# A transformer layer's attention: the causal mask moved from TensorE to GpSimd, and VectorE's key sums moved from a PSUM bank to an SBUF copy

## The chip, the cores and the metric

One core of a Trainium2 chip. The time is device microseconds (us) from the first to the last work of one execution; the median over runs is what counts. Engines by their names in the profile: PE is TensorE (PEld its weight loads), DVE is VectorE, ACT is ScalarE, POOL is GpSimd, SP is SyncE, whose queue issues most DMAs.

## The reference, cut to what matters

The layer is: modulated layer norm, attention with cross-head mixing, residual, layer norm, a mixture of 8 experts with a shared one, residual. There are 2 sequences of 512 rows, 256 channels, 16 heads of 16. All is fp32. The part that the change touches:

```python
logits = einsum('bnth,bnsh->bnts', q, k)
logits = cross_head_proj(logits, pre_...)      # adds terms of rank 2 over heads, and scalings
logits = where(tril, logits, finfo.min)
probs = softmax(logits)
probs = cross_head_proj(probs, post_...)       # h_k = einsum('bnts,bsin->btsi', probs, post_kw1), ...
o = einsum('bnts,bnsh->bnth', probs, v)
```

The key-side part of the second mixing needs, for each of 2 ranks, a sum over all heads of the transposed probabilities, each head weighted by a factor of the key row: the key sums.

## The kernel before, in words

Every engine has one instruction stream written out by hand, with semaphores between them. For each of the two sequences (`b`) there is a loop of pairs: 8 pairs of heads (`q`), and in a pair 4 tiles of 128 query rows (`t`), so 32 steps `u = 4 q + t`. `j` is the head within the pair. At tile `t` only the `t + 1` key tiles at or below the diagonal are computed. In the text, t0 to t3 are the steps of a pair by their `t`.

In step `u` (names as in the code):

- ACT `products(u)` (lines 628 and 630): writes the rank-1 product of HQ into the logit bank of each head, and the rank-2 product into the SBUF tile ZT; `prod_ready` counts it. It runs one step ahead of the exponentials.
- PE `logits(u)`: two matmuls of query times key (L1209), then per head 2 (t + 1) matmuls of HK with the diagonal matrices DG (L1217), each 128x128 in fp32 and so two passes, and at last, on the diagonal block, one bf16 matmul of the identity with `mask_b` (L1218), which adds 1e30 above the diagonal (logits are kept negated, so the largest value is a masked one). `logit_mm` is counted behind it.
- DVE `logits(u)` (L879): adds bank and ZT into XH in SBUF and takes the row minimum. ACT `exponentials(u)` (L641) follows, in place.
- DVE `sums_inverted(u)` (L889, a reciprocal of the row sums, counted by `rsum_ready`), one step later. POOL `sum_weights(u)` waits for that alone: w1r (L471), then the diagonal matrices RD_T (L474) that normalise. Then comes POOL `diagonals(q + 1, t)` (L463), the DG for the next pair, and at the end of the loop `value_factors` (L482) in its place.
- DVE `query_sums(u)` (L900): 4 `scalar_tensor_tensor` over XH, into Hp ("early" in the profile), both sources in SBUF.
- PE `transposes(u)` (L1229), five steps later: matmuls of XH with RD_T into banks 4 and 5. ACT `transposed(u)` (L650) copies each bank to the SBUF tile PTS (PT or "big" in the profile), double buffered by `u % 2`. PE `values(u)` (L1242) reads PTS, and DVE `key_sums(u)` (L912): 4 `scalar_tensor_tensor` into Hk ("late" in the profile), of 512, 384, 256 or 128 columns, which read the bank although they wait for the copy (`pt_ready`). `hk_added` counts them, and PE's transposes of the next step wait for it, since they write the same banks.

The order of DVE within loop round `u` is `sums_inverted(u-1)`, `logits(u)`, `key_sums(u-5)`, `query_sums(u-1)`; that of POOL is `sum_weights(u-1)`, `diagonals(q+1, t)`; that of ACT is `products(u+1)`, `transposed(u-5)`, `exponentials(u)`; that of PE is `logits(u)`, `transposes(u-5)`, `values(u-6)`. So at t0, t1, t2 and t3 of a round the key sums have 128, 512, 384 and 256 columns, and the query sums 512, 128, 256 and 384. After the 32 steps seven more rounds drain the lags. Then PE waits for all `hp_added` and `hk_added` before it goes on. On SP, the weights of experts 4 to 7 and of the shared expert are loaded once `own_mm` shows that the second sequence's last transposes are done; they land in `big`, where half of the XH and PTS buffers lie.

Of the kernel before, what the change touches and what calls it, by code (L numbers as in the profile page):

```python
# [11 lines left out]
P = 128  # L12
# [5 lines left out]
MASKED = 1e30  # L18
# [27 lines left out]
def adaln_layer(nc, x, w_qkv, w_oT, dw1, qkw, dd_w, router_w, gate_w, up_w, down_w,  # L46
# [24 lines left out]
    with ExitStack() as ctx:  # L71
# [54 lines left out]
        def spare(n):  # L126
# [115 lines left out]
        pair_ready, vw_ready = sem("pair_ready"), sem("vw_ready")  # L242
        own_T, own_mm, own_read, sums_clear, seedable, rsum_ready, w1r_ready, rd_ready, hk_added = (
            sem(n) for n in ("own_T", "own_mm", "own_read", "sums_clear", "seedable", "rsum_ready", "w1r_ready", "rd_ready", "hk_added"))
        logit_mm, logit_read, prod_ready = sem("logit_mm"), sem("logit_read"), sem("prod_ready")
        exp_done, hp_added = sem("exp_done"), sem("hp_added")
        pt_mm, pt_ready, pv_mm = sem("pt_mm"), sem("pt_ready"), sem("pv_mm")

# [94 lines left out]
        @block.sync  # L343
        def _(sp):
            sp.dma_start(c_s[:, :].rearrange("p (k b) -> p k b", k=KT),
                         cT.rearrange("(k p) b -> p k b", p=P)).then_inc(d_c, 16)
            for k in range(KT):
                sp.dma_start(wmod_s[k][:, 0:2 * D], wmod[P * k:P * (k + 1), 0:2 * D]).then_inc(d_wm, 16)
            sp.dma_start(xs[:, :, :], x.rearrange("(a p) d -> p a d", p=P)).then_inc(d_x, 16)
            sp.dma_start(wqkv_s[:, :, :], w_qkv.rearrange("(k p) n -> p k n", p=P)).then_inc(d_w, 16)  # L350
            sp.dma_start(dw1_s[:, :, :], dw1.rearrange("(k p) n -> p k n", p=P)).then_inc(d_w, 16)
            sp.dma_start(qkw_s[:, :, :], qkw.rearrange("c k m -> k c m")).then_inc(d_w, 16)
            sp.dma_start(ddw_s[:, :, :], dd_w.rearrange("(k p) n -> p k n", p=P)).then_inc(d_w, 16)
            for k in range(KT):
                sp.dma_start(wmod_s[k][:, 2 * D:], wmod[P * k:P * (k + 1), 2 * D:]).then_inc(d_w, 16)
            sp.dma_start(woT_s[:, :, :], w_oT.rearrange("(k p) n -> p k n", p=P)).then_inc(d_w, 16)
            sp.dma_start(rw_s[:, :, :], router_w.rearrange("(k p) n -> p k n", p=P)).then_inc(d_w, 16)

            sp.wait_ge(zeros_ready, 1)
            sp.dma_start(slots_in[0:NSLOT * P, :].rearrange("(a p) d -> p a d", p=P), bc(zeros, 1, NSLOT)).then_inc(d_zero, 16)  # L360

            def load_expert(base, gate, up, down, landed):
                g, d = expert_weights(base)
                sp.dma_start(g[:, :, 0:F], gate.rearrange("(k p) n -> p k n", p=P)).then_inc(landed, 16)
                sp.dma_start(g[:, :, F:2 * F], up.rearrange("(k p) n -> p k n", p=P)).then_inc(landed, 16)
                sp.dma_start(d, down.rearrange("(k p) n -> p k n", p=P)).then_inc(landed, 16)

            def load_rows(b, g, p):

                q = b * PAIRS + 2 * g + p  # L370
                after(sp, logit_read, 2 * TI * (q - 1))
                for dst, src in ((QCg, QC), (KCg, KC)):
                    sp.dma_start(dst[64 * p:64 * p + 64, :], src[64 * p:64 * p + 64, g, :]).then_inc(d_rows[p], 16)

            for b in range(B):
                sp.wait_ge(stack_act, (b + 1) * 4 * TI)
                for g in range(G):
                    for p in range(2):
                        load_rows(b, g, p)
                        e = g * 2 + p  # L380
                        if b == B - 1 and e < EARLY:
                            sp.wait_ge(hk_mm, B * 8)
                            sp.wait_ge(hk_copied, B * 8)
                            sp.wait_ge(vk_ready, NT)
                            load_expert(big[:, e * EW:(e + 1) * EW], gate_w[e], up_w[e], down_w[e], d_gu)

            sp.wait_ge(own_mm, B * G)
            for e in range(EARLY, E):
                load_expert(big[:, e * EW:(e + 1) * EW], gate_w[e], up_w[e], down_w[e], d_gu)
            load_expert(shared_s, shared_gate, shared_up, shared_down, d_shared)  # L390

            for r in range(RING):
                sp.sem_inc(d_y[r], 16)
            for j in range(NSLOT):
                sp.wait_ge(y_ready, j + 1)
                sp.dma_start(slots_out[P * j:P * (j + 1), :], slot_y[:, j % RING, :]).then_inc(d_y[j % RING], 16)
            for t in range(NT):
                sp.wait_ge(out_ready, t + 1)
                sp.dma_start(out[P * t:P * (t + 1), :], xs[:, t, :]).then_inc(d_out, 16)
            sp.wait_ge(d_out, 16 * NT)  # L400
# [3 lines left out]
        def _(pool):  # L404
# [32 lines left out]
            for b in range(B):  # L437
# [27 lines left out]
                def sum_weights(u):  # L465
# [7 lines left out]
                    after(pool, pt_mm, 2 * (U - 2 * TI) + 2)  # L473
                    pool.tensor_tensor(RD_T[q % 2][t], bc(ident[:, :], 1, 2), bc(rsum[:, t, :], 2, P), ALU.mult).then_inc(rd_ready, 1)  # L474

                def value_factors(i):

                    s, r = i // R, i % R
                    if i == 0:
                        pool.wait_ge(vk_ready, (b + 1) * TI)  # L480
                        pool.wait_ge(logit_read, 2 * ((b + 1) * STEPS - TI))
                    pool.tensor_tensor(VW[:, s, r, :].rearrange("p (n h) -> p n h", n=N), VK[:, s, :, 0, :],  # L482
                                       bc(weights_of(b * TI + s)[:, 3, 2 + r, :], 2, HD), ALU.mult).then_inc(vw_ready, 1)

                pool.wait_ge(k_ready, (b + 1) * 2 * TI)
                for s in range(TI):
                    diagonals(0, s)
                for u in range(STEPS + 1):
                    t, q = at(u)
                    if u >= 1:  # L490
                        sum_weights(u - 1)
                    if q + 1 < PAIRS:
                        diagonals(q + 1, t)
                    if STEPS - TI < u <= STEPS:
                        for i in range(2):
                            value_factors(2 * (u - STEPS + TI - 1) + i)
# [28 lines left out]
        def _(act):  # L525
# [67 lines left out]
            for b in range(B):  # L593
# [49 lines left out]
                def transposed(u):  # L643

                    s, q = at(u)
                    U = b * STEPS + u
                    after(act, pv_mm, U - 1)
                    for j in range(2):
                        act.wait_ge(pt_mm, 2 * U + j + 1)
                        act.activation(PTS[u % 2][j][:, 0:P * (TI - s)], bank[4 + j][:, 0:P * (TI - s)], ACT.Copy).then_inc(pt_ready, 1)  # L650
# [69 lines left out]
        def _(dve):  # L720
# [99 lines left out]
            for b in range(B):  # L820
# [49 lines left out]
                def logits(u):  # L870

                    t, q = at(u)
                    U = b * STEPS + u
                    for j in range(2):
                        dve.wait_ge(logit_mm, 2 * U + j + 1)
                        after(dve, pt_mm, 2 * (U - 2 * TI) + j + 1)
                        after(dve, hp_added, 2 * (U - 2 * TI) + j + 1)
                        dve.sem_inc(dve_step, 1)
                        dve.tensor_tensor_reduce(out=XH[q % 2][j][:, TRI[t]:TRI[t + 1]], in0=bank[u % 2 * 2 + j][:, 0:P * (t + 1)], in1=ZT[u % 2][j][:, 0:P * (t + 1)],  # L879
                                                 scale=1.0, scalar=3e38, op0=ALU.add, op1=ALU.min,  # L880
                                                 accum_out=rowmin[:, t, j:j + 1]).then_inc(logit_read, 1)
# [21 lines left out]
                def key_sums(u):  # L903

                    s, q = at(u)
                    U = b * STEPS + u
                    for j in range(2):
                        dve.wait_ge(pt_ready, 2 * U + j + 1)
                        after(dve, hk_added, 2 * U + j)
                        for r in range(R):  # L910
                            hk = Hk[:, r, TRK[s]:TRK[s + 1]]
                            ins = dve.scalar_tensor_tensor(hk, bank[4 + j][:, 0:P * (TI - s)], weight(b * TI + s, 3, r, 2 * q + j), hk, ALU.mult, ALU.add)  # L912
                        ins.then_inc(hk_added, 1)

                def own_outputs(g):
# [151 lines left out]
        def _(pe):  # L1067
# [74 lines left out]
            for b in range(B):  # L1142
# [56 lines left out]
                def logits(u):  # L1199
# [12 lines left out]
                    for j in range(2):  # L1212
                        bk = bank[u % 2 * 2 + j]
                        for s in range(t + 1):
                            for r in range(R):
                                off = TRK[s] + P * (t - s)
                                pe.matmul(bk[:, s * P:(s + 1) * P], HK[:, r, off:off + P], DG[:, p, s, r, j, :], start=False, stop=False, skip_group_check=True)  # L1217
                        pe.matmul(bk[:, t * P:(t + 1) * P], ident_b[:, :], mask_b[:, :], start=False, stop=True, skip_group_check=True).then_inc(logit_mm, 1)  # L1218

                def transposes(u):  # L1220

# [1 line left out]
                    U = b * STEPS + u  # L1223
                    pe.wait_ge(rd_ready, U - s + TI)
                    for j in range(2):
                        after(pe, hk_added, 2 * (U - 1) + j + 1)
                        after(pe, pt_ready, 2 * (U - 1) + j + 1)
                        for t in range(s, TI):
                            mm = pe.matmul(bank[4 + j][:, (t - s) * P:(t - s + 1) * P], XH[q % 2][j][:, TRI[t] + s * P:TRI[t] + (s + 1) * P],  # L1229
# [221 lines left out]
```

## Time and profile before

| | us |
|---|---|
| median of 3 runs | 687.72 (685.12 to 688.59) |
| the profiled execution | 682.28 |
| span in its profile | 680.5 |
| PE busy | 603.0 (89%) |
| DVE busy | 492.1 (72%) |
| ACT busy | 340.8 (50%) |
| POOL busy | 178.3 (26%) |

The span runs from the first to the last instruction. The busy shares are means over stages with different limits, so they do not tell what sets the time of a stage. The loops of pairs of the two sequences run from about 104 to 286 us and from 353 to 535 us; ahead of each lie projections, behind each the output of the attention, and from about 570 us on the experts.

### The profile page before, as it was taken

Reading aid. Unit: us, or ns where it says so; the run is one execution under the profiler, and the core shown is the slowest. Engines: PE = TensorE matmul, PEld = TensorE weight load, DVE = VectorE, ACT = ScalarE, POOL = GpSimd, SP = SyncE. Lnnn points to the kernel's source line nnn. Section 1 sums busy time; section 2 is a strip of 40 time slices with the busy share of each in tenths; the row PEclk is TensorE's granted clock in tenths of the full one; section 3 lists DMA queues with packets and bytes.
Section 4 is the critical chain, followed back from the end, with each engine's and each line's share of the span. In section 5 each row is a group of like instructions: output and inputs, shape, how many; then the busy total and the mean of one; then the engine's idle time right before and its main releaser. Section 6 shows DMA issues by size and latency. Waiting matters only on the chain.

```text
span 680.5 us, 11500 instructions
## 1 busy us (share of the span) xinstructions
PE 603.0 (89%) x3788; PEld 453.3 (67%) x3788; DVE 492.1 (72%) x1269; ACT 340.8 (50%) x879; POOL 178.3 (26%) x290
## 2 busy tenths in 40 slices
PE   3999999899999998786988999999997785979990
PEld 1787657787787876475857878777775464646650
DVE  5444973889999999755766799999999647634434
ACT  2445628776768665210638577667782211313320
POOL 1000443333343323101424333333332002351104
PEclk9899998899999999899899999999998997689995
DMA  8200010000000000000023020000000430022214
GB/s 293 82 2 0 1 32 1 16 17 17 16 2 18 16 2 1 0 1 0 17 68 98 7 63 16 18 16 11 7 2 0 131 104 0 8 94 63 77 47 132
DMA packets 20474, 25.45 MB, mean 37 GB/s; under 512 B 3296, under 2 KB 16352, under 8 KB 20416
## 3 DMA queue, kind: packets, MB, share of 16 engines
q1 hardware_dynamic: 18928, 20.66, 10.1%
q0 software_dynamic: 1488, 4.07, 2.0%
q8 instruction: 31, 0.51, 0.3%
q14 instruction: 27, 0.22, 0.1%
HBM read 14.49 MB, written 6.03 MB: 30 GB/s over the span
## 4 chain that ended last, share of the span: by engine, by line
PE 77%; DVE 11%; issue 3%; DMA 2%; ACT 2%; POOL 2%; SPq 1%; POOLq 0%; DVEq 0%; ACTq 0%
PE bank L1217 23%; PE bank L1229 10%; PE bank L1209 7%; PE bank L1242 5%; PE bank L1376 4%; PE bank L1287 3%; PE bank L1292 3%; PE bank L1180 3%; PE bank L1169 2%; PE bank L1101 2%; PE bank L1392 2%; PE bank L1158 2%; DVE late L912 2%; PE bank L1110 2%; DVE early L900 1%
## 5 line engine op out<-in xcount | busy, mean ns | idle before, releaser
L1217 PEld LDWEIGHTS bank<-DG,HK 128*128 128x128 f32 x1280 | 156.9, 196 | 29.5 <-issue 22.1
L1217 PE MATMUL bank<-DG,HK 128*128 128x128 f32 x1280 | 171.2, 287 | 0.0
L912 DVE SCALAR_TENSOR_TENSOR late<-bank,W,late 128x512 f32<-128x512 f32 (+3 forms) x256 | 129.0, 546 | 13.2 <-ACT PT L650 2.9
L471 POOL TENSOR_TENSOR w1r<-W,rsum 128x4 f32<-128x4 f32 x64 | 12.9, 202 | 243.9 <-DVE rsum L889 243.9
L463 POOL TENSOR_TENSOR DG<-ident,W 128x512 f32<-128x512 f32 x64 | 72.0, 1131 | 8.3 <-DVE big L823 8.3
L628 ACT ACTIVATE bank<-HQ,W 128x128 f32<-128x128 f32 (+3 forms) x128 | 61.8, 513 | 19.1 <-PE bank L1196 19.1
L650 ACT ACTIVATE PT<-bank 128x512 f32<-128x512 f32 (+1 forms) x64 | 31.4, 491 | 79.6 <-PE bank L1229 79.2
L900 DVE SCALAR_TENSOR_TENSOR early<-big,w1r,early 128x128 f32<-128x128 f32 (+3 forms) x128 | 66.0, 556 | 1.1
L1209 PE MATMUL bank<-KCg,QCg 32*128 32x128 f32 (+3 forms) x256 | 52.2, 482 | 7.9 <-ACT Y L630 3.6
L1209 PEld LDWEIGHTS bank<-KCg,QCg 32*128 32x128 f32 x256 | 19.7, 183 | 33.8 <-issue 33.6
L641 ACT ACTIVATE big<-big,rowmin 128x128 f32<-128x128 f32 (+3 forms) x64 | 35.2, 552 | 7.0 <-DVE rowmin L879 7.0
L1030 DVE SCALAR_TENSOR_TENSOR Y<-Y,bank 128x256 f32<-128x256 f32 x23 | 9.7, 421 | 38.6 <-ACT Y L702 38.6
L448 POOL COPY late<-big 128x256 f32<-128x256 f32 x8 | 4.7, 588 | 121.9 <-issue 63.4
L900 DVE SCALAR_TENSOR_TENSOR early<-X,w1r,early 128x128 f32<-128x128 f32 (+3 forms) x64 | 34.8, 584 | 0.0
L900 DVE SCALAR_TENSOR_TENSOR early<-late,w1r,early 128x128 f32<-128x128 f32 (+3 forms) x64 | 32.5, 549 | 1.1
L650 ACT ACTIVATE big<-bank 128x384 f32<-128x384 f32 (+1 forms) x64 | 22.9, 377 | 16.0 <-PE bank L1229 14.1
L707 ACT ACTIVATE hT<-bank 128x256 f32<-128x256 f32 x23 | 8.8, 384 | 41.5 <-PE bank L1383 41.5
L676 ACT ACTIVATE hT<-bank 128x256 f32<-128x256 f32 x8 | 3.1, 384 | 52.2 <-PE bank L1298 52.2
L630 ACT ACTIVATE X<-HQ,W 128x128 f32<-128x128 f32 (+1 forms) x64 | 28.6, 494 | 0.0
L941 DVE TENSOR_TENSOR ou<-bank,W 128x256 f32<-128x256 f32 x16 | 6.0, 420 | 30.8 <-PE bank L1292 30.8
L1218 PE MATMUL bank<-mask_b,ident_b 128*128 128x128 bf16 x128 | 28.3, 221 | 0.0
L1376 PE MATMUL bank<-big,O 128*128 x60 | 28.2, 593 | 0.0
(229 smaller groups left out, 1269.4 us busy)
## 6 DMA issues: line engine op xcount, KB each, us to landing
QCg<-QC SPq DMA_DIRECT2D x16, 128.0 KB, 2.2
KCg<-KC SPq DMA_DIRECT2D x16, 128.0 KB, 2.3
big<-in_gate_w SPq DMA_DIRECT2D x8, 256.0 KB, 3.7
big<-in_up_w SPq DMA_DIRECT2D x8, 256.0 KB, 3.9
big<-in_down_w SPq DMA_DIRECT2D x8, 256.0 KB, 5.0
slots_in<-late SPq DMA_DIRECT2D x1, 1920.0 KB, 11.9
DG<-slots_in POOLq DMA_DIRECT2D x15, 128.0 KB, 2.3
slots_out<-PT SPq DMA_DIRECT2D x15, 128.0 KB, 1.7
```

The source lines that it names most:

```text
L463: pool.tensor_tensor(DG[:, q % 2, s, :, :, :], bc(bc(ident[:, :], 1, 2), 1, R), bc(w2, 3, P), ALU.mult).then_inc(pair_ready, 1)
L628: act.activation(bank[u % 2 * 2 + j][:, 0:P * (t + 1)], HQ[:, 0, TRI[t]:TRI[t + 1]], ACT.Copy, scale=weight(b * TI + t, 0, 2, 2 * q + j))
L630: ins = act.activation(ZT[u % 2][j][:, 0:P * (t + 1)], HQ[:, 1, TRI[t]:TRI[t + 1]], ACT.Copy, scale=weight(b * TI + t, 0, 3, 2 * q + j))
L641: act.activation(x, x, ACT.Exp, bias=rowmin[:, t, j:j + 1], scale=-1.0, accum_out=rowsum[:, t, j:j + 1]).then_inc(exp_done, 1)
L650: act.activation(PTS[u % 2][j][:, 0:P * (TI - s)], bank[4 + j][:, 0:P * (TI - s)], ACT.Copy).then_inc(pt_ready, 1)
L900: ins = dve.scalar_tensor_tensor(hp, XH[q % 2][j][:, TRI[t]:TRI[t + 1]], w1r[:, t, r, j:j + 1], hp, ALU.mult, ALU.add)
L912: ins = dve.scalar_tensor_tensor(hk, bank[4 + j][:, 0:P * (TI - s)], weight(b * TI + s, 3, r, 2 * q + j), hk, ALU.mult, ALU.add)
L1209: pe.matmul(bank[u % 2 * 2 + j][:, 0:P * (t + 1)], QCg[row:row + 32, P * t:P * (t + 1)], KCg[row:row + 32, 0:P * (t + 1)], start=False, st ...
L1217: pe.matmul(bk[:, s * P:(s + 1) * P], HK[:, r, off:off + P], DG[:, p, s, r, j, :], start=False, stop=False, skip_group_check=True)
L1229: mm = pe.matmul(bank[4 + j][:, (t - s) * P:(t - s + 1) * P], XH[q % 2][j][:, TRI[t] + s * P:TRI[t] + (s + 1) * P], RD_T[q % 2][t][:, j, : ...
L1242: mm = pe.matmul(bank[6 + g % 2][col:col + 32, P * s:T], VK[:, s, 2 * q + j, :, :].rearrange("p u h -> p (u h)"), PTS[u % 2][j][:, 0:P * ( ...
L1376: mm = pe.matmul(bank[n % 2][:, :], src[:, c, :], w[:, c, :], start=(c == 0), stop=(c == KT - 1))
```

## The change

The mask matmul of PE is removed, and the last L1217 matmul closes the group. POOL gets `masked_terms(u)`: after `prod_ready`, two affine selects of 128x128, which write 1e30 above the diagonal of the diagonal block of ZT, for each head. POOL does that for step 0 ahead of the loop, and for step `u + 1` at the end of round `u`. DVE waits for `masked_ready` ahead of each logit read. The key sums read PTS in place of the bank. So PE's transposes no longer wait for `hk_added`; ACT's copies do (for the key sums of two steps before, since PTS is double buffered). SP waits for all `hp_added` and `hk_added` too, ahead of the late expert loads.

```diff
@@ sync
             sp.wait_ge(own_mm, B * G)
+            sp.wait_ge(hp_added, 2 * B * STEPS)
+            sp.wait_ge(hk_added, 2 * B * STEPS)
@@ gpsimd
+                def masked_terms(u):
+
+                    t, q = at(u)
+                    pool.wait_ge(prod_ready, b * STEPS + u + 1)
+                    for j in range(2):
+                        z = ZT[u % 2][j][:, P * t:P * (t + 1)]
+                        pool.affine_select(out=z, in_=z, compare_op=ALU.is_ge, fill=MASKED, base=0, pattern=[[-1, P]], channel_multiplier=1).then_inc(masked_ready, 1)
+
@@
                     diagonals(0, s)
+                masked_terms(0)
                 for u in range(STEPS + 1):
                     t, q = at(u)
                     if u >= 1:
                         sum_weights(u - 1)
                     if q + 1 < PAIRS:
                         diagonals(q + 1, t)
+                    if u + 1 < STEPS:
+                        masked_terms(u + 1)
@@ scalar, transposed(u)
                     after(act, pv_mm, U - 1)
+                    after(act, hk_added, 2 * (U - 1))
@@ vector, logits(u)
                         dve.wait_ge(logit_mm, 2 * U + j + 1)
+                        dve.wait_ge(masked_ready, 2 * U + j + 1)
@@ vector, key_sums(u)
-                            ins = dve.scalar_tensor_tensor(hk, bank[4 + j][:, 0:P * (TI - s)], weight(b * TI + s, 3, r, 2 * q + j), hk, ALU.mult, ALU.add)
+                            ins = dve.scalar_tensor_tensor(hk, PTS[u % 2][j][:, 0:P * (TI - s)], weight(b * TI + s, 3, r, 2 * q + j), hk, ALU.mult, ALU.add)
@@ tensor, logits(u)
-                                pe.matmul(bk[:, s * P:(s + 1) * P], HK[:, r, off:off + P], DG[:, p, s, r, j, :], start=False, stop=False, skip_group_check=True)
-                        pe.matmul(bk[:, t * P:(t + 1) * P], ident_b[:, :], mask_b[:, :], start=False, stop=True, skip_group_check=True).then_inc(logit_mm, 1)
+                                mm = pe.matmul(bk[:, s * P:(s + 1) * P], HK[:, r, off:off + P], DG[:, p, s, r, j, :], start=False, stop=(s == t and r == R - 1), skip_group_check=True)
+                        mm.then_inc(logit_mm, 1)
@@ tensor, transposes(u)
-                        after(pe, hk_added, 2 * (U - 1) + j + 1)
                         after(pe, pt_ready, 2 * (U - 1) + j + 1)
```

## Rows read from the trace of the kernel before

**Rows 1.** Chain that ended last, 208 to 231 us, shares by line.

```profile
by line: PE bank L1217 47.9%; PE bank L1229 20.4%; PE bank L1209 16.2%; PE bank L1242 11.5%; PE bank L1250 2.6%; PE bank L1218 2.2%; issue 0.3%
```

**Rows 2.** Windows: PE, PEld, DVE, ACT, POOL busy, clock, DMA share, GB/s.

```profile
208.50:229.90 21.40, 21.33 (x165) 16.72 (x165) 20.04 (x55) 15.55 (x41) 7.07 (x12) 1.00 0.06 13
...
126.60:285.80 159.20, 153.57 (x1158) 118.77 (x1156) 145.34 (x383) 105.16 (x276) 49.54 (x87) 0.99 0.04 10
```

**Rows 3.** Waits of DVE, 126.6 to 285.8 us: us in total, times, longest.

```profile
DVE big L879 <- PE bank L1218: 3.7, 6, 1.2
DVE late L879 <- PE bank L1218: 2.1, 3, 0.9
DVE late L912 <- ACT PT L650: 1.4, 2, 1.0
DVE late L912 <- DVE late L912: 0.9, 2, 0.5
DVE late L912 <- ACT big L650: 0.7, 3, 0.3
```

**Rows 4.** Timeline of PE's weight loads in steps t2 and t0: start, length.

```profile
215.03 1.42 PEld L1217 LDWEIGHTS bank<-DG,HK 128*128 128x128 f32 x12
...
216.48 0.75 PEld L1229 LDWEIGHTS bank<-RD,X 128*128 128x128 f32 x6
...
227.27 0.53 PEld L1217 LDWEIGHTS bank<-DG,HK 128*128 128x128 f32 x4
...
227.82 0.30 PEld L1229 LDWEIGHTS bank<-RD,X 128*128 128x128 f32 x2
```

**Rows 5.** Group by form: an affine select of POOL, from the start of the kernel.

```profile
L410 POOL TENSOR_SCALAR_AFFINE_SELECT ident<-ident 128x128 f32<-128x128 f32 x1 | 0.3, 288 | 0.2 <-POOL ident_b L407 0.2
```

**Rows 6.** Timeline, DVE and POOL, round u = 4, no key sums yet.

```profile
122.26 0.16 DVE L889 RECIPROCAL rsum<-rowsum 128x2 f32<-128x2 f32 x1
...
122.65 0.61 POOL L474 TENSOR_TENSOR RD<-ident,rsum 128x256 f32<-128x256 f32 x1
...
122.75 2.52 DVE L900 SCALAR_TENSOR_TENSOR early<-X,w1r,early 128x512 f32<-128x512 f32 x2
...
123.22 1.49 POOL L463 TENSOR_TENSOR DG<-ident,W 128x512 f32<-128x512 f32 x1
...
125.30 1.42 DVE L900 SCALAR_TENSOR_TENSOR early<-late,w1r,early 128x512 f32<-128x512 f32 x2
...
126.63 0.16 DVE L889 RECIPROCAL rsum<-rowsum 128x2 f32<-128x2 f32 x1
```

**Rows 7.** Timeline, DVE and POOL, steady rounds: query sums at t0, then t1.

```profile
189.58 2.85 DVE L900 SCALAR_TENSOR_TENSOR early<-big,w1r,early 128x512 f32<-128x512 f32 x4
...
212.88 0.16 DVE L889 RECIPROCAL rsum<-rowsum 128x2 f32<-128x2 f32 x1
...
213.62 2.92 DVE L912 SCALAR_TENSOR_TENSOR late<-bank,W,late 128x512 f32<-128x512 f32 x4
...
213.84 1.04 POOL L463 TENSOR_TENSOR DG<-ident,W 128x512 f32<-128x512 f32 x1
```

**Rows 8.** Timeline, the rounds at t2 and t3 that follow.

```profile
216.77 0.71 ACT L630 ACTIVATE Y<-HQ,W 128x512 f32<-128x512 f32 x1
...
218.59 1.05 POOL L463 TENSOR_TENSOR DG<-ident,W 128x512 f32<-128x512 f32 x1
...
218.65 2.38 DVE L912 SCALAR_TENSOR_TENSOR late<-bank,W,late 128x384 f32<-128x384 f32 x4
...
223.45 0.15 DVE L889 RECIPROCAL rsum<-rowsum 128x2 f32<-128x2 f32 x1
...
224.87 0.69 DVE L879 CUSTOM_DVE_ANT_0 big<-bank,Y 128x512 f32<-128x512 f32 x1 [0.67 <-PE bank L1218]
```

**Rows 9.** Timeline at the end of the second sequence's loop.

```profile
534.04 0.61 DVE L912 SCALAR_TENSOR_TENSOR late<-bank,W,late 128x128 f32<-128x128 f32 x2 [0.18 <-ACT big L650]
...
535.86 0.37 SPq L364 DMA_DIRECT2D big<-in_gate_w  x1
```

More of the change, by code:

```diff
@@ L244, in adaln_layer @@
             sem(n) for n in ("own_T", "own_mm", "own_read", "sums_clear", "seedable", "rsum_ready", "w1r_ready", "rd_ready", "hk_added"))
-        logit_mm, logit_read, prod_ready = sem("logit_mm"), sem("logit_read"), sem("prod_ready")
+        logit_mm, logit_read, prod_ready, masked_ready = sem("logit_mm"), sem("logit_read"), sem("prod_ready"), sem("masked_ready")
         exp_done, hp_added = sem("exp_done"), sem("hp_added")
```

## The prediction

> **What bounds the kernel now.** I first asked for the chain of waits in the steady part of a loop of pairs. From 208 to 231 us it is PE and nothing else: L1217, L1229, L1209 and L1242 hold over 95% of it, and 0.3% is issue [rows 1]. The windows agree: in the pair from 208.5 to 229.9 PE is busy 21.33 of 21.40 us, at a granted clock of 1.00 (the 2.4 GHz level). But look at DVE in the same row: 20.04 of 21.40 us, with ACT at 15.55 and POOL at 7.07 [rows 2]. So two engines are almost full, and a gain on PE is worth only what DVE has free. That is the list of DVE's waits. In the stretch from the first key sums to the last, 126.6 to 285.8 us, DVE waits 5.8 us for PE's logits and 3.0 us ahead of key sums, 8.8 us in all [rows 3] out of 159.2 us [rows 2]; the rest that is not busy, some 5 us, is gaps between its instructions and stays. The second sequence runs the same stretch from 375.5 to 534.7 us.
>
> **The mask matmul.** A run of 12 L1217 weight loads with one mask matmul behind it takes 1.45 us from start to the next line's start (215.03 to 216.48), and one of 4 takes 0.55 us (227.27 to 227.82) [rows 4]. Eight loads more are 0.90 us, 0.1125 each; 12 of them are 1.35 us, so the mask costs 0.10 us. There are 8 in a pair and 64 in a sequence. PE gets 0.8 us per pair, 6.4 us per sequence, if it stays the bound. In the first 4 steps it does, as DVE has no key sums yet: a gain of 0.8 us per sequence.
>
> **The affine selects.** 128 are added, and the one fp32 select of this size took 288 ns with DVE idle [rows 5], so POOL is busy 37 us more. Are they in time? At t2 POOL ends its diagonals at 218.59 + 1.05 = 219.64 us; ACT wrote the last ZT of the next step by 216.77 + 0.71 = 217.48 us; two selects end near 220.2 us, and DVE wants them after the reciprocal of 223.45 us [rows 8]. In general POOL's part of a round would end 0.96 + 1.04 + 0.58 = 2.6 us after the reciprocal, and a round lasts 21.4 / 4 = 5.35 us in the mean. As a wait they cost nothing. If POOL fell behind by more than the 2.7 us left, DVE would stand at its logits, and with it ACT's exponentials, the next reciprocal and the query and key sums queued behind. The head costs nothing either: the selects of step 0 need only ACT's first products, while DVE waits for PE's first logits.
>
> **The key sums from SBUF.** By itself this is a small gain. Four L900 of 512 columns, which read SBUF, take 2.85 us, and four L912 of 512, which read the bank, 2.92 us [rows 7]. I take 0.07 us for each of the 32 steps, 2.2 us per sequence. It is the other half of this edit that counts: L912 becomes an instruction with two SBUF sources, as L900 is. Rows 6 show what happens when such a one meets POOL. In round u = 4 no key sums stand between the logits and the query sums, so L900 starts 0.49 us after the reciprocal, under POOL's L474 and L463. The first two L900 take 2.55 us (122.75 to 125.30), the next two, with POOL idle, 1.33 us (125.30 to 126.63); and L463, elsewhere 1.04 us [rows 7], takes 1.49. Both are delayed, and DVE loses 1.22 us. Now the steady round: there L463 runs wholly under the four L912 that read the bank, L463 keeps its 1.04 us and the L912 their 2.92 [rows 7]. An instruction with one source in PSUM is not disturbed; one with two in SBUF is. The change turns the first kind into the second exactly where POOL does its work, since POOL is released by the reciprocal that stands just ahead of the logits and the key sums.
>
> The Trainium skill, page "SBUF — State Buffer", section "SBUF: two separate sides", has the rule behind this: VectorE and GpSimd share a port pair under an exclusive lock, taken by a VectorE instruction in a two-port mode or with two SBUF inputs, or by a GpSimd one; the loser blocks for the whole instruction. The trace agrees: 1.49 us is 1.04 us and the rest of a running L900. It speaks against this change. By its letter every overlap would be lost whole; that is the third rival.
>
> **The price per round.** In round u = 4 the overlap with the first L900 was 122.65 + 0.61 - 122.75 = 0.51 us of L474, and L463's own 1.04 us: 1.55 us, of which 1.22 were lost [rows 6]. So I take 0.17 us less than the overlap for each POOL instruction. L474 ends 1.00 us after the reciprocal starts, and L463 starts at 0.96. The key sums start:
> - t0: at about 0.5 us, as L900 did in rows 6: 1.22 us lost.
> - t1: at 0.74 us [rows 7]: 0.26 - 0.17 of L474 and 1.04 - 0.17 of L463, 0.96 us.
> - t2: 0.06 us after L463 [rows 8]: 0.98 - 0.17 = 0.81 us.
> - t3: without the wait of 0.67 us at 224.87 + 0.69 - 0.67 - 223.45 = 1.44 us [rows 8]; L463 still has 0.56 us: 0.39 us.
>
> Key sums run in 32 rounds, of which 27 (u = 5 to 31) have this POOL work: six at t0 and seven of each other. The last pair has no diagonals; the value factors take their place in its last three rounds, two instructions of about the same sum. So 5 x 1.22 + 0.35 + 7 x (0.96 + 0.81 + 0.39) = 21.6 us. To this come the selects, two a round in 26 rounds, each between two key sums: 52 x (0.288 - 0.17) = 6.2 us. Bounds for one: 0, if it hides in the gap between two DVE instructions, and 0.29 us, its whole length (15.1 us). I take 0.12, by the rows for the longer POOL instructions. In all 27.8 us per sequence.
>
> **Waits that move.** ACT's copies wait for the key sums two steps back. In its queue the products of the next step come first, and those need a logit read that DVE does after these key sums, so the wait is over when ACT reaches it: nothing. If it were not, the exponentials stand behind it. PE's transposes lose their wait for `hk_added`; that ends the 0.9 us and part of the 2.1 us of DVE's waits for copies [rows 3], counted below since DVE has no waits left. SP's new waits stand ahead of 15 loads; its old one let them go at 535.86 us, and the last key sums end before, at 534.65 us [rows 9]. DVE stays ahead there, as PE's and ACT's last steps follow it: nothing. The loads are not wanted before the experts, past 570 us.
>
> **The sum.** DVE becomes the bound. The stretch of 159.2 us takes 159.2 - 8.8 - 2.2 + 27.8 = 176.0 us, 16.8 more; the head gives 0.8 back. That is +16.0 us per sequence and +32.0 us in all. PE needs 159.2 - 5.4 us there and has slack. Against the profiled execution, 682.28 us, this gives 714.3 us. The median of the runs shown is 0.8% above that execution; on its scale I predict 719.7 us.
>
> **The rivals.**
> - *No blocking, PE is relieved* (the other side). It needs key sums from SBUF to run beside POOL as those from the bank do. Then DVE needs 159.2 - 8.8 - 2.2 = 148.2 us, PE's 5.4 us count whole, with 0.9 at the tail and 0.8 at the head: 7.1 per sequence, 14.2 in all, 668.1 us, or 673 on the median's scale. Rows 2 speak for it, rows 6 against. It decides where the blocking is under 4.7 us per sequence.
> - *Blocking, but no more than DVE has free.* If the blocking is near 11.8 us per sequence (8.8 + 2.2 + 0.8), the time stays at 688. It needs less than half of what rows 6 give.
> - *The whole instruction is lost each time.* By the overlaps without the 0.17: 5 x 1.55 + 0.52 + 7 x (1.30 + 0.98 + 0.56) + 15.1 = 43.3 us, 31.5 more per sequence, 745 us, 751 on the median's scale. Against it stand the 1.22 of 1.55 us in rows 6.
> - *The selects come late.* With locks against it, POOL's chain of a round grows by a key sum for each of its instructions, some 0.7 us each at 512 columns. At t1 the selects would be done 1.00 + 0.6 + 1.04 + 0.7 + 0.29 + 0.7 + 0.29 = 4.6 us after the reciprocal, and the next logit read comes after a round of near 5.35 + 0.96 - 0.07 us. It decides from a chain longer by 1.6 us; if the seven t1 and t2 rounds each lost 0.3 us beyond that, 8 us in all: 728.
> - *Half rate with two fp32 SBUF sources.* The Trainium skill, page "Vector Engine (DVE) Microarchitecture Reference", section "Points that are easy to get wrong", says that a `scalar_tensor_tensor` with two non-bf16 SBUF sources runs at half throughput. As a mechanism here it would about double the key sums, four of which take 2.92 us at 512 columns and 2.38 at 384 [rows 7, 8], so some 2.1 us in the mean of the sizes: over 60 us more in 32 rounds, 120 in all, some 840 us. L900 is of this form already, and its four take 2.85 us against 2.92 [rows 7].
>
> **How the numbers follow.** The forecast 0.78; whole loss 0.10; late selects 0.04; no blocking 0.05; blocking within the slack 0.02; half rate 0.01. The largest unknown is the select: at 0 the sum is 12.4 us lower (707), at 0.29 us 17.8 higher (738). With some 3 us for the terms of L474 and t3, the range is 704 to 740; the ends of the other cases beyond it hold about 2 in 10. About 0.5%, 3.4 us, is what a measurement can tell from no change. Faster 0.05, same 0.02, slower 0.93.
>
> **What would show it.** In the profile after, L912 by form is longer in the mean, above all at t0 to t2, and L463 rises from 1.04 us in steady rounds towards 1.3 to 1.7. DVE's waits for PE's logits are gone, the chain of a pair runs through L912 and L900, PE is busy near 20.3 of some 24 us, and a pair takes 24 us in place of 21. The selects are short, and nothing waits for them. It would be wrong if four L912 of 512 columns kept 2.9 us under POOL's work (then the first rival), or if DVE's list of waits showed the selects (then the fourth).

## The result, and the profile after

The changed kernel takes 708.13 us (median of 4 runs, 706.73 to 709.23) against 686.42 us before (median of 4 runs): 1.0313 of it, 95% interval 1.0274 to 1.0353. It is slower by 21.7 us, the other way from what its parts seem meant for. The profiled execution took 707.9 us against 682.28, 25.6 us more.

The page of the changed kernel: busy times, and the chain's shares by engine.

```profile
PE 602.5 (85%) x3660; PEld 454.4 (64%) x3660; DVE 531.9 (75%) x1269; ACT 338.7 (48%) x879; POOL 240.8 (34%) x418
...
PE 40%; DVE 37%; issue 11%; ACT 5%; POOL 3%; DMA 2%; DVEq 1%; SPq 1%; POOLq 0%; ACTq 0%
```

DVE has the same number of instructions as before and is busy 39.8 us longer. The chain of the whole execution was PE by 77%; now DVE has 37% of it. One steady pair of heads in the windows (PE, PEld, DVE, ACT, POOL busy, clock, DMA share, GB/s), and DVE's waits over the first sequence's stretch of key sums:

```profile
215.30:239.20 23.90, 20.83 (x152) 15.71 (x151) 23.31 (x56) 15.29 (x41) 11.04 (x20) 0.95 0.05 12
```

```profile
DVE late L927 <- DVE late L927: 0.9, 2, 0.5
DVE late L927 <- ACT PT L664: 0.9, 1, 0.9
DVE big L894 <- PE bank L1232: 0.7, 1, 0.7
```

The same kind of pair took 21.4 us, with PE at 21.33 and DVE at 20.04 [rows 2]. Now DVE is at 23.31 of 23.90 us, its waits have gone from 8.8 us [rows 3] to 2.5, and none of them in this stretch is for the selects. (Lines moved: L912 is L927 now, L900 is L915, L889 is L904, L879 is L894, POOL's L463, L474 are L465, L476, and L484 is the select.)

The timeline of that pair, DVE and POOL, t0 to t3:

```profile
215.26 0.16 DVE L904 RECIPROCAL rsum<-rowsum 128x2 f32<-128x2 f32 x1
...
215.75 2.53 DVE L927 SCALAR_TENSOR_TENSOR late<-big,W,late 128x128 f32<-128x128 f32 x4
...
216.23 1.09 POOL L465 TENSOR_TENSOR DG<-ident,W 128x512 f32<-128x512 f32 x1
...
217.28 0.34 POOL L484 TENSOR_SCALAR_AFFINE_SELECT hT<-hT 128x128 f32<-128x128 f32 x1
...
217.58 0.29 POOL L484 TENSOR_SCALAR_AFFINE_SELECT Y<-Y 128x128 f32<-128x128 f32 x1
...
221.72 3.86 DVE L927 SCALAR_TENSOR_TENSOR late<-PT,W,late 128x512 f32<-128x512 f32 x4
...
221.93 1.49 POOL L465 TENSOR_TENSOR DG<-ident,W 128x512 f32<-128x512 f32 x1
...
223.38 0.99 POOL L484 TENSOR_SCALAR_AFFINE_SELECT X<-X 128x128 f32<-128x128 f32 x2
...
227.64 1.04 POOL L465 TENSOR_TENSOR DG<-ident,W 128x512 f32<-128x512 f32 x1
...
227.69 3.22 DVE L927 SCALAR_TENSOR_TENSOR late<-big,W,late 128x384 f32<-128x384 f32 x4
...
234.60 2.42 DVE L927 SCALAR_TENSOR_TENSOR late<-PT,W,late 128x256 f32<-128x256 f32 x4
...
239.18 0.16 DVE L904 RECIPROCAL rsum<-rowsum 128x2 f32<-128x2 f32 x1
```

At t1 the four key sums take 3.86 us, where they took 2.92 [rows 7]; at t2 3.22 where they took 2.38 [rows 8]. POOL's diagonals took 1.04 us at t1 and now 1.49. Those 1.49 us are the same number as in rows 6, where two SBUF sources met POOL before the change. At t0 and t2 they take 1.09 and 1.04 us: there it is DVE that loses the time and POOL hardly any. The selects are longer too: in the mean of all t1 and t3 steps 0.475 us, where one with DVE idle took 0.288 [rows 5].

```profile
L484 POOL TENSOR_SCALAR_AFFINE_SELECT X<-X 128x128 f32<-128x128 f32 x64 | 29.2, 475 | 21.6 <-ACT X L643 21.5
```

The pair is 23.92 us long (215.26 to 239.18).

The ends of the stretch, in the changed kernel: first key-sum round of each sequence, and the first instruction behind the last key sum.

```profile
126.38 0.15 DVE L904 RECIPROCAL rsum<-rowsum 128x2 f32<-128x2 f32 x1
...
298.76 0.42 DVE L936 TENSOR_TENSOR O<-bank,DD 128x256 f32<-128x256 f32 x1
...
389.15 0.15 DVE L904 RECIPROCAL rsum<-rowsum 128x2 f32<-128x2 f32 x1
...
560.24 0.41 DVE L936 TENSOR_TENSOR O<-bank,DD 128x256 f32<-128x256 f32 x1
```

So the stretch takes 172.4 us in the first sequence and 171.1 in the second, where it took 159.2 in each [rows 2]: 25.1 of the 25.6 us lie here.

### The profile page after: what moved, and what is told of

Same layout as the page of the kernel before. It is cut to its first block, busy times and chain, and to the rows that moved or that the text cites. A ratio compares the mean times of both kernels' runs of the same rounds, so it can differ in the third digit from the quotient of the medians.

```text
span 706.1 us, 11438 instructions
## 1 busy us (share of the span) xinstructions
PE 602.5 (85%) x3660; PEld 454.4 (64%) x3660; DVE 531.9 (75%) x1269; ACT 338.7 (48%) x879; POOL 240.8 (34%) x418
## 4 chain that ended last, share of the span: by engine, by line
PE 40%; DVE 37%; issue 11%; ACT 5%; POOL 3%; DMA 2%; DVEq 1%; SPq 1%; POOLq 0%; ACTq 0%
DVE late L927 16%; DVE early L915 9%; PE bank L1232 6%; PE bank L1390 4%; PE bank L1301 3%; PE bank L1306 2%; PE bank L1195 2%; PE bank L1116 2%; PE bank L1184 2%; PE bank L1406 2%; PE bank L1243 2%; PE bank L1173 2%; PE bank L1125 2%; PE bank L1224 2%; DVE big L894 2%
## 5 line engine op out<-in xcount | busy, mean ns | idle before, releaser
L927 DVE SCALAR_TENSOR_TENSOR late<-PT,W,late 128x512 f32<-128x512 f32 (+1 forms) x128 | 92.6, 763 | 4.5 <-ACT PT L664 0.9
L927 DVE SCALAR_TENSOR_TENSOR late<-big,W,late 128x384 f32<-128x384 f32 (+1 forms) x128 | 80.8, 671 | 4.6 <-DVE late L927 0.9
L1224 PE MATMUL bank<-KCg,QCg 32*128 32x128 f32 (+3 forms) x256 | 54.1, 496 | 30.4 <-ACT Y L643 25.6
L465 POOL TENSOR_TENSOR DG<-ident,W 128x512 f32<-128x512 f32 x64 | 77.2, 1210 | 8.1 <-DVE big L837 8.1
L915 DVE SCALAR_TENSOR_TENSOR early<-big,w1r,early 128x128 f32<-128x128 f32 (+3 forms) x128 | 65.4, 551 | 1.1
L484 POOL TENSOR_SCALAR_AFFINE_SELECT X<-X 128x128 f32<-128x128 f32 x64 | 29.2, 475 | 21.6 <-ACT X L643 21.5
L654 ACT ACTIVATE X<-X,rowmin 128x128 f32<-128x128 f32 (+3 forms) x32 | 17.9, 560 | 36.0 <-DVE rowmin L894 36.0
L915 DVE SCALAR_TENSOR_TENSOR early<-X,w1r,early 128x128 f32<-128x128 f32 (+3 forms) x64 | 35.1, 588 | 0.0
L915 DVE SCALAR_TENSOR_TENSOR early<-late,w1r,early 128x128 f32<-128x128 f32 (+3 forms) x64 | 32.6, 550 | 1.1
L1243 PE MATMUL bank<-Y,big 128*128 128x128 f32 x96 | 20.0, 327 | 11.1 <-POOL qkw_s L476 10.9
L721 ACT ACTIVATE hT<-bank 128x256 f32<-128x256 f32 x23 | 8.8, 383 | 41.6 <-PE bank L1397 41.6
```

Of the source, the lines that this page charges most:

```text
L465: pool.tensor_tensor(DG[:, q % 2, s, :, :, :], bc(bc(ident[:, :], 1, 2), 1, R), bc(w2, 3, P), ALU.mult).then_inc(pair_ready, 1)
L484: pool.affine_select(out=z, in_=z, compare_op=ALU.is_ge, fill=MASKED, base=0, pattern=[[-1, P]], channel_multiplier=1).then_inc(masked_rea ...
L654: act.activation(x, x, ACT.Exp, bias=rowmin[:, t, j:j + 1], scale=-1.0, accum_out=rowsum[:, t, j:j + 1]).then_inc(exp_done, 1)
L915: ins = dve.scalar_tensor_tensor(hp, XH[q % 2][j][:, TRI[t]:TRI[t + 1]], w1r[:, t, r, j:j + 1], hp, ALU.mult, ALU.add)
L927: ins = dve.scalar_tensor_tensor(hk, PTS[u % 2][j][:, 0:P * (TI - s)], weight(b * TI + s, 3, r, 2 * q + j), hk, ALU.mult, ALU.add)
L1224: pe.matmul(bank[u % 2 * 2 + j][:, 0:P * (t + 1)], QCg[row:row + 32, P * t:P * (t + 1)], KCg[row:row + 32, 0:P * (t + 1)], start=False, st ...
```

## The experiments

Two theories stood. **Turns**: key sums with two SBUF sources and POOL's instructions hold each other up. **Selects**: the new work on POOL, by itself or as a wait of DVE, costs the time. Nine runs follow, one of them the changed kernel again. All ratios are to the kernel before in runs on the same chip.

**e1, the mask alone.** The changed kernel, with the key sums from the bank and PE's wait as before:

```diff
-dve.scalar_tensor_tensor(hk, PTS[u % 2][j][:, 0:P * (TI - s)], ...)
+dve.scalar_tensor_tensor(hk, bank[4 + j][:, 0:P * (TI - s)], ...)
-                    after(act, hk_added, 2 * (U - 1))
+                        after(pe, hk_added, 2 * (U - 1) + j + 1)
-            sp.wait_ge(hp_added, 2 * B * STEPS)
-            sp.wait_ge(hk_added, 2 * B * STEPS)
```

> Only the mask moves to GpSimd; the key sums read the bank and PE keeps its wait for them. Theory (the loss comes from key sums with two SBUF sources that take turns with GpSimd): faster than before by 9 to 14 us, some 0.98 to 0.987 of it; four key sums of 512 columns stay near 2.9 us and POOL's diagonals at 1.04 us. Rival (the selects, as work or as a wait of VectorE, cause the loss): slower than before by most of the 21.7 us, with VectorE waiting for POOL.

Measured: 675.32 us (before 684.23), 0.9866 [0.9817, 0.9915]. It is faster than before, by about 9 us, the lower end of what was expected. Its timeline at t0, t1 and t3:

```profile
205.88 0.16 DVE L901 RECIPROCAL rsum<-rowsum 128x2 f32<-128x2 f32 x1
...
206.36 1.32 DVE L924 SCALAR_TENSOR_TENSOR late<-bank,W,late 128x128 f32<-128x128 f32 x4
...
207.60 1.53 DVE L912 SCALAR_TENSOR_TENSOR early<-X,w1r,early 128x512 f32<-128x512 f32 x2
207.84 0.75 POOL L482 TENSOR_SCALAR_AFFINE_SELECT hT<-hT 128x128 f32<-128x128 f32 x1
208.55 0.73 POOL L482 TENSOR_SCALAR_AFFINE_SELECT Y<-Y 128x128 f32<-128x128 f32 x1
209.16 1.41 DVE L912 SCALAR_TENSOR_TENSOR early<-late,w1r,early 128x512 f32<-128x512 f32 x2
...
211.24 2.92 DVE L924 SCALAR_TENSOR_TENSOR late<-bank,W,late 128x512 f32<-128x512 f32 x4
211.46 1.04 POOL L463 TENSOR_TENSOR DG<-ident,W 128x512 f32<-128x512 f32 x1
212.46 0.54 POOL L482 TENSOR_SCALAR_AFFINE_SELECT X<-X 128x128 f32<-128x128 f32 x2
...
222.60 1.86 DVE L924 SCALAR_TENSOR_TENSOR late<-bank,W,late 128x256 f32<-128x256 f32 x4
...
226.61 0.16 DVE L901 RECIPROCAL rsum<-rowsum 128x2 f32<-128x2 f32 x1
```

With the bank as source, key sums and POOL are undisturbed again (2.92 and 1.04 us), and two selects take 0.54 us. At t0 the selects fall under query sums, which have two SBUF sources. There the two selects take 0.75 and 0.73 us, which fits a wait for a running query sum, and the two query sums 1.53 us against 1.41 for the next two. The pair is 20.73 us long (205.88 to 226.61), against 21.4 before. These rows also give the uncontested lengths that the rows of before did not show: 1.32 us at t0 and 1.86 at t3, which became 2.53 and 2.42 in the changed kernel.

**e2, the key sums alone.** The kernel before with the source PTS, its mask matmul kept:

```diff
-dve.scalar_tensor_tensor(hk, bank[4 + j][:, 0:P * (TI - s)], ...)
+dve.scalar_tensor_tensor(hk, PTS[u % 2][j][:, 0:P * (TI - s)], ...)
+                    after(act, hk_added, 2 * (U - 1))
-                        after(pe, hk_added, 2 * (U - 1) + j + 1)
+            sp.wait_ge(hp_added, 2 * B * STEPS)
+            sp.wait_ge(hk_added, 2 * B * STEPS)
```

> Only the key sums move to the SBUF copy; the mask stays a matmul. Theory (taking turns): slower than before by 14 to 20 us, 1.02 to 1.03 of it, a steady pair of heads takes 23 us or more, key sums of 512 columns have a mean over 900 ns. Rival (the selects cause the loss): the time of before within 0.5%, or faster by the wait that PE loses.

Measured: 705.69 us, 1.0303 [1.0255, 1.035]. That is 21.5 us slower: this edit alone gives the loss. Its key sums of 512 columns by form, and in the timeline at t1 and t2:

```profile
L915 DVE SCALAR_TENSOR_TENSOR late<-PT,W,late 128x512 f32<-128x512 f32 x64 | 54.8, 896 | 4.0 <-ACT PT L653 2.4
```

```profile
222.67 3.77 DVE L915 SCALAR_TENSOR_TENSOR late<-PT,W,late 128x512 f32<-128x512 f32 x4
...
228.55 3.19 DVE L915 SCALAR_TENSOR_TENSOR late<-big,W,late 128x384 f32<-128x384 f32 x4
```

The expected mean of over 900 ns was missed by 4 ns; the loss is somewhat above the 14 to 20 us that were expected. A steady pair took 23.66 us. The selects theory falls with e1 and e2 together.

**e3, no mask at all**, in the kernel before: L1218 is left out, and the last L1217 matmul closes the group.

```diff
-                        pe.matmul(bk[:, t * P:(t + 1) * P], ident_b[:, :], mask_b[:, :], start=False, stop=True, ...).then_inc(logit_mm, 1)
+                        mm.then_inc(logit_mm, 1)
```

> The kernel before without its mask: nothing is added above the diagonal, and the rest is the same. It prices the mask matmuls. At 0.10 us each, 56 of 64 per sequence on the path: faster by 10 to 13 us. If they hid behind weight loads (the other reading of PE's records, 0.06 us each): faster by 6 to 8 us. If VectorE is the true bound: under 3 us.

Measured: 676.64 us, 0.9867 [0.9822, 0.9913], about 9 us. It lies between the two readings: spread over 128 or 112 matmuls, 0.07 to 0.08 us each. e1 gives the same ratio, so as far as the runs can tell, moving the mask to POOL keeps all that dropping it could give.

**e4, the selects twice** in the changed kernel:

```diff
+                        pool.affine_select(out=w, in_=w, ...).then_inc(masked_ready, 1)
+                    for j in range(2):
+                        pool.wait_ge(masked_ready, 4 * (b * STEPS + u) + j + 1)
-                        dve.wait_ge(masked_ready, 2 * U + j + 1)
+                        dve.wait_ge(masked_ready, 4 * U + j + 3)
```

> The changed kernel with each pair of affine selects done twice. The forecast's price of 0.12 us a select gives 12 us more than the changed kernel; the whole length of 0.29 us gives 30 us more. The trace of the changed kernel shows some 0.10 us for the first select of a round and nothing for the second; then 2 to 8 us more.

Measured: 712.62 us, 1.0393 [1.0345, 1.0442], against 1.0313 to 1.0328 for the changed kernel. That is 4 to 6 us for 128 more selects, half or less of the forecast's price. The intervals of the two ratios touch, so the size is rough.

**e5 and e6, without most of POOL's diagonals.** In the changed kernel (e5) and in the one before (e6) the diagonal matrices of pairs 2 to 7 (counted from 0) are not computed; those of the first two are used again.

```diff
-                    if q + 1 < PAIRS:
+                    if q + 1 < 2:
                         diagonals(q + 1, t)
+                    elif q + 1 < PAIRS:
+                        after(pool, logit_read, 2 * TI * (b * PAIRS + q))
+                        pool.sem_inc(pair_ready, 1)
```

> The changed kernel without POOL's diagonal matrices of the third to eighth pair (the ones of the first two pairs are used again, so the computation is another one; the rest is the same). Theory (VectorE and GpSimd take turns): 24 instructions of 1.04 us per sequence are gone, of which 22 lie under key sums; VectorE gets back up to 0.85 us for each that met the key sums at t0 to t2 and some 0.5 at t3, so 10 to 18 us in 20 rounds per sequence as far as PE, at 20.3 us a pair, allows: 20 to 30 us faster than the changed kernel, to 0.985 to 1.0 of before. Rival (key sums from SBUF are slow by themselves, or their waits are the cause): within 3 us of the changed kernel.

> The control: the kernel before without the same diagonal matrices. Theory: its key sums read the bank and PE bounds it, so POOL's work is free; within 2 us of before. Rival (POOL's diagonals delay PE or VectorE anyway): faster by more than 5 us.

Measured: e5 677.86 us, 0.9909 [0.9878, 0.994], 27 us or more below the changed kernel. e6 686.31 us, 1.0026 [0.9994, 1.0059]: no gain. The same instructions cost nothing beside key sums from the bank; beside those from SBUF, taking them away returns the whole loss of 21.7 us and part of PE's gain. The new waits of ACT and SP are still in e5, so they are not the cause. Key sums of 512 columns by form, e5 and then e6:

```profile
L930 DVE SCALAR_TENSOR_TENSOR late<-PT,W,late 128x512 f32<-128x512 f32 x64 | 47.9, 789 | 4.3 <-ACT PT L667 2.6
```

```profile
L915 DVE SCALAR_TENSOR_TENSOR late<-bank,W,late 128x512 f32<-128x512 f32 x64 | 45.0, 745 | 4.3 <-ACT PT L653 2.6
```

In the changed kernel that mean is 936 ns. The key sums of e7 (below) that read SBUF after POOL's last work have 747 ns. So the SBUF source is not slow by itself; it is slow beside POOL. That also rules out the rival of half rate.

```profile
L927 DVE SCALAR_TENSOR_TENSOR late<-PT,W,late 128x512 f32<-128x512 f32 x64 | 57.4, 936 | 2.6 <-ACT PT L664 0.9
```

```profile
L929 DVE SCALAR_TENSOR_TENSOR late<-PT,W,late 128x512 f32<-128x512 f32 x8 | 5.6, 747 | 0.2
```

**e8 and e9, the price of the selects.** e8 is e2 with e3's edit: key sums from SBUF, no mask, so the changed kernel without its selects. e9 is the changed kernel again, beside it.

> Key sums from SBUF as in the changed kernel, and no mask anywhere (nothing is added above the diagonal), so it is the changed kernel without its selects. It prices the selects against the run of the changed kernel beside it. At the forecast's 0.12 us each: 12 us faster than the changed kernel. At what the traces show, some 0.1 us for a round's pair: 5 us faster, with a steady pair of heads near 22.9 and 23.6 us instead of 23.1 and 23.9.

> The changed kernel itself, on the same chip as the run before it: 1.027 to 1.035 of the kernel before, as measured first.

Measured: e8 706.90 us, 1.0317 [1.0268, 1.0366]; e9 707.66 us, 1.0328 [1.028, 1.0376]. The runs do not tell them apart, which rules out the forecast's 12 us but does not price the selects. The traces do, though each is a single execution, and that of e8 is the shortest of its six. The second sequence's stretch in e8, then in e9:

```profile
385.39 0.16 DVE L892 RECIPROCAL rsum<-rowsum 128x2 f32<-128x2 f32 x1
...
555.54 0.42 DVE L924 TENSOR_TENSOR O<-bank,DD 128x256 f32<-128x256 f32 x1
```

```profile
389.07 0.15 DVE L904 RECIPROCAL rsum<-rowsum 128x2 f32<-128x2 f32 x1
...
560.76 0.42 DVE L936 TENSOR_TENSOR O<-bank,DD 128x256 f32<-128x256 f32 x1
```

170.15 us against 171.69: the selects of a sequence cost 1.5 us. In the first sequence it is 170.9 against 172.3, the same. But the first profile of the changed kernel had 171.1 in the second sequence, so the price is 1 to 1.5 us. In the steady pairs the four key sums of a step take, at t0 to t3, 2.44, 3.77, 3.19 and 2.38 us in e8 and 2.53, 3.86, 3.22 and 2.42 in e9: 0.25 us a pair, 0.06 a round. A pair takes 23.66 us in e8 and 23.92 in e9. That is somewhat less than was expected even with what the traces of the changed kernel had shown. The mask matmul, in turn, costs nothing in such a kernel: e2, which has it, is at 1.0303, and e8, which has not, at 1.0317.

DVE's key sums alone in the first sequence's stretch (length, busy time, clock, DMA share, GB/s), before, in e8 and in e9:

```profile
126.60:285.80 159.20, 64.51 (x128) 0.99 0.04 10
```

```profile
126.40:297.30 170.90, 84.28 (x128) 0.95 0.04 9
```

```profile
126.90:299.20 172.30, 86.11 (x128) 0.94 0.04 9
```

**e7, a version that beats both.** e1, but the last four key sums of each sequence read the SBUF copy; they run after POOL's last work there.

```diff
+        LATE = 28
+dve.scalar_tensor_tensor(hk, (PTS[u % 2][j] if u >= LATE else bank[4 + j])[:, 0:P * (TI - s)], ...)
+                        if u - 1 < LATE:
+                            after(pe, hk_added, 2 * (U - 1) + j + 1)
+                    if u - 2 >= LATE:
+                        after(act, hk_added, 2 * (U - 1))
```

> The mask on GpSimd as in e1, with key sums from the bank in the steps where POOL works, and from SBUF only in the last four steps of each sequence (u from 28 on), which run after POOL's last work there; PE drops its wait for key sums and ACT takes one only there. Theory: e1's gain of 9 us, and at the tail VectorE's 0.9 us of waits and some of PE's per sequence: 10 to 13 us faster than before, 0.981 to 0.985. Rival (the SBUF copy costs by itself): slower than e1.

Measured: 674.32 us, 0.9846 [0.9796, 0.9896], as expected. It beats the kernel before. Against e1 it is 0.2% lower with intervals that overlap, so its own part is not shown by the times. In its profiled execution the granted clock from 350 to 362 us, at the start of the second loop, was 0.86 where e1's had 1.00, so the one may hide the other.

## Why the prediction was right, and where it was off

**What bounds.** PE before, DVE after: shown by the windows and the waits.

**The key sums.** The step that decided, two SBUF sources against POOL's diagonals, is shown by e2, e5 and e6, and its price held. Against the uncontested lengths of e1 and of rows 7 and 8, the four key sums of e8, which has no selects, grew by 1.12, 0.85, 0.81 and 0.52 us at t0 to t3. The forecast for them was 1.22, 0.96, 0.81 and 0.39. In the whole stretch they grew by 19.8 us, where it had 21.6. Both engines were to lose, and the forecast wanted POOL's diagonals at 1.3 to 1.7 us; by form their mean rose only from 1.131 to 1.210 us, since in the steady pair they are held up at t1 alone.

That the length of the stretch came out so well was in part luck. Without selects the forecast's stretch was 159.2 - 8.8 - 2.2 + 21.6 = 169.8 us; e8 has 170.9 and 170.15. But the 2.2 us that the SBUF source was to give back are not there: without POOL beside them, 512 columns take 747 ns in e7 from SBUF and 746 before from the bank. And the 8.8 us of waits do not all go: e8's DVE still waits 2.6 us in the first sequence's stretch and 1.8 in the second's. These two misses would make the stretch longer; the 1.8 us less of blocking, and some 2 us by which gaps and other instructions got shorter, take them back.

The Trainium skill, page "SBUF — State Buffer", section "SBUF: two separate sides", says that of the two instructions the one that starts first keeps the shared port pair for its whole length and the other is blocked meanwhile. For the diagonals the trace nearly agrees: at t2 of e2 0.81 us are lost of an overlap of some 1 us. For VectorE's loss to the selects it differs, and the measurement decides.

**The selects.** This term was mis-sized: "52 x (0.288 - 0.17) = 6.2 us" per sequence measured 1 to 1.5 us (e8 against e9 and the first profile). The rule from rows 6, overlap less 0.17 us for each POOL instruction, was taken from instructions of 0.6 and 1.04 us and carried to one of 0.288; its lower bound of 0 was the nearer. (The product is 6.1; the forecast took 0.12 for the bracket.) In the two sequences this is 9 to 10 us too much, most of what the forecast was off on the profile's scale. What the forecast had not seen is that the selects do the waiting: they have 0.46 to 0.475 us each in the mean, and POOL's busy time rose by 62.5 us (178.3 to 240.8) where 37 were forecast. As a wait of DVE they cost nothing in the steady rounds, as forecast.

**The mask matmul.** 0.10 us each was the price on PE. e1 and e3 gain about 9 us where the first rival had 14.2, of which 12.4 were for the mask; PE's gain was real but smaller. In the changed kernel nothing of it is left in the pairs (e2 against e8), since DVE bounds them, as forecast.

**The head of the loops.** The forecast gave 0.8 us back in each sequence. From the first reciprocal of a loop to the one that opens the key sums, the two sequences took 18.7 and 18.5 us before, 18.5 and 18.2 in e9, and 18.2 and 20.1 in the first profile of the changed kernel. So 0.3 to 0.5 us came back, and in one place the head got longer instead. The windows show why, first the changed kernel, then the one before in the same part:

```profile
369.00:377.00 8.00, 8.00 (x48) 6.97 (x48) 2.81 (x12) 6.12 (x14) 4.40 (x10) 0.72 0.25 82
```

```profile
357.00:365.00 8.00, 7.56 (x58) 5.88 (x58) 4.44 (x17) 7.23 (x18) 3.53 (x6) 1.00 0.39 96
```

PE is full or nearly so in both, but at a granted clock of 0.72 against 1.00, and has 48 matmul records where it had 58. e9, the same kernel, does not have a longer head there. So this belongs to the execution, not to the change; it hides some of the selects' miss in the profiled execution. Why the clock was lower in this one is open.

**The scale.** On the profile's scale the forecast was 714.3 us against 707.9. Then it was put up by 5.4 us, since the runs of before lay 0.8% above their profiled execution. The runs of the changed kernel do not: 708.13 against 707.9. That is nearly half of the distance between 719.7 and 708.13 us. How long a run of the kernel before takes goes with its granted clock: of its 45 runs beside the experiments, the 26 with a mean granted clock of 0.949 or more took 682.0 to 685.1 us, the 19 with 0.937 to 0.947 took 685.1 to 691.9. The profiled execution had 0.949. The clocks of the first four runs are not on record, and why they differ between runs is open.

**The waits that move** cost nothing that shows, but they are not all empty as forecast. Over the whole profiled execution DVE's list has 4.3 us for selects, all in the heads of the two loops. They cost next to nothing: the heads of e8, without selects, take 18.4 and 18.2 us, those of e9 18.5 and 18.2. ACT's list has one wait of 1.4 us for a key sum, in the drain of the second sequence (0.9 in e9). From the end of that stretch to the end of the span it is 145.8 us before and 145.9 after, so SP's later loads cost nothing either; they were not tried by themselves.

## What to carry to other kernels

Before an operand of VectorE is moved from PSUM to SBUF, look at what GpSimd does in the same microseconds: here a `scalar_tensor_tensor` with one source in PSUM ran free beside GpSimd's diagonals (745 ns at 512 columns), one with two in SBUF did not (936 ns). This trace had both kinds before the change, and their meeting priced the edit before it was made. Where two edits come in one change, measure each: here one was worth 9 us and the other cost over 20. And check a forecast term by term, since a good sum can hold misses that cancel.

## What the runs showed of the hardware

A price for contention does not carry over in proportion to an instruction's length: a GpSimd diagonal of 1.04 us cost VectorE 0.81 us (e2, t2), while a pair of affine selects of 0.29 us each cost it 0.06 us a round (1.5 us over 26 rounds) and was itself stretched to 0.46 to 0.475 us a select. When VectorE has slack, as in e1, even selects stretched to 0.75 us under query sums leave the pair at 20.73 us. With GpSimd out of the way, the source made no difference to VectorE: 512 columns took 747 ns from SBUF (e7) and 745 from the bank.
